# A fused vision-text block: eight gelu slots and a new order of steps, the second norm's scale applied late, query and key products in two column tiles

### What does this kernel compute?

```python
def _layernorm(x, axis=-1, eps=1e-05):
    m = jnp.mean(x, axis=axis, keepdims=True)
    v = jnp.var(x, axis=axis, keepdims=True)
    return (x - m) / jnp.sqrt(v + eps)

# attention (H=8 heads, 16 channels each; q and k use 8)
qkv = group_norm(x @ W_qkv, gn_qkv_scale, gn_qkv_bias)
logits = einsum('bhdi,bhdj->bhij', q, k) + einsum('bhdi,dij->bhij', q, rpe_k) + einsum('bhdi,dij->bhij', k, rpe_q)
attn = softmax(logits, axis=3)
out = group_norm(attn applied to v and to rpe_v, gn_out_scale, gn_out_bias)

# feed-forward (E=8 experts, dff=512)
logits = einsum('btd,de->bte', x, Wg)
top_p, _ = top_k(softmax(logits), 2); top_p = top_p / sum(top_p)
for i in range(2):
    w_in = x * top_p[..., i:i + 1]
    h = gelu(einsum('btd,edf->ebtf', w_in, W1) + b1, approximate=False)
    out = out + einsum('ebtf,efd->btd', h, W2) + b2_sum

# whole
h = concat([tok(x), txt], axis=1)
h = h + attn(layernorm(h)); h = h + ffn(layernorm(h))
```

### What was edited?

- RING is 8 instead of 4, LAG is 4 instead of 3, and the waits of the ring are the same in every step (counts are raised at the start).
- SCHEDULE is a new list. Between "place0" and "bcast" it has 23 "c" instead of 18; three "a" at the end as before.
- The mean of the second norm is subtracted by a product with I - 1/128 instead of by a mean product and a subtraction.
- The second norm's scale is no longer broadcast. Logits come from the centred values; the difference of the top two is multiplied by the scale, and the gate is multiplied by it before the broadcast that it had already.
- The normalization of q and k ("nqk") and that of v ("nv") have places of their own in the list.
- The query and key products write 64 partitions each in column tiles, instead of 128 with zero-padded weights.

```diff
 NF = E * FF // P
-RING = 4
-LAG = 3
+RING = 8
+LAG = 4
 SUM_LAG = 2
...
 _at = 0
-for _n, _w in (("ident", P), ("ones", P), ("g8", P), ("g4", P), ("head", 2 * P), ("mask_bh", BH), ("mask_r", 8), ("mask_q", 8), ("place", HD + HD + HD)):
+for _n, _w in (("ident", P), ("ones", P), ("cen", P), ("g8", P), ("g4", P), ("head", 2 * P), ("mask_bh", BH), ("mask_r", 8), ("mask_q", 8), ("place", HD + HD + HD)):
     CO[_n] = (_at, _w)
...
-EARLY = "txt mean1 var1 bc1 proj gmean gvar gaff".split()
+EARLY = "txt mean1 var1 bc1 proj gmean gvar gaff nqk nv".split()
 OUTPUT = "w2t ot otr ocopy".split()
 SCHEDULE = (
-    "c c c am0 c qs0 c c vt hkeep log0 am1 log1 qs1 log2 am2 log3 qs2 log4 log5 am3 log6 qs3 log7 txt log8 "
-    "qs4 log9 mean1 log10 log11 var1 log12 tr0 tr1 bc1 rel0 c tr2 inv rel1 c tr3 rel2 tr4 rel3 tr5 rel4 tr6 rel5 rel6 "
-    "proj c pv0 c rec0 gmean pv1 c rec1 gvar place0 c place1 gaff c c omean c ovar c c oaff c oh2 c mean2 c var2 c c "
-    "bc2 c gate c c gate2 c c c c bcast w2t xin w2t w2t ot a otr a ocopy hres a"
+    "c qs0 c qs1 vt am0 qs2 c log0 am1 am2 log1 log2 qs3 hkeep log3 log4 log5 am3 log6 log7 log8 txt log9 mean1 log10 log11 qs4 var1 log12 c tr0 c bc1 c tr1 inv rel0 tr2 rel1 tr3 rel2 tr4 rel3 tr5 rel4 tr6 rel5 rel6 proj pv0 gmean rec0 pv1 gvar rec1 place0 c place1 c omean gaff c ovar c c c c c nqk c c oaff c c onorm c oh2 c c mean2 c c var2 c top c c gate c gate2 c c bcast w2t w2t xin w2t nv a a w2t ot a otr ocopy hres"
 ).split()
...
         con=sb("con", [P, NCONST]),
-        wq_z=sb("wq_z", [P, 192]),
-        wk_z=sb("wk_z", [P, 192]),
+        wq_z=sb("wq_z", [P, H * DK]),
+        wk_z=sb("wk_z", [P, H * DK]),
         wv_s=sb("wv_s", [P, P]),
...
             vec = R["vec"]
-            for dst, src in [(R["con"][:, :], a["consts"]), (R["wq_z"][:, 64:128], a["wq"]), (R["wk_z"][:, 64:128], a["wk"]),
+            for dst, src in [(R["con"][:, :], a["consts"]), (R["wq_z"][:, :], a["wq"]), (R["wk_z"][:, :], a["wk"]),
                              (R["wv_s"][:, :], a["wv"]), (vec[:, 0:4], a["gn_in"][:, 0:4]), (vec[:, 4:8], a["gn_in"][:, 4:8]),
...
             vt v_copied tr_ready tr0_copied tr1_copied wm_done pv_done pv_ready inv_part inv_ready rec_done o_part obn omv omean ospread ovar ove orstd oaff_part oaffine
-            onorm h2_ready logits top_done dl_ready e_ready e1_ready p1_ready bcast_ready
+            onorm h2_ready logits top_done dl_ready e_ready e1_ready gap_ready p1_part p1_ready bcast_ready
             xp_done ffn_in xh_done gtmp otmp rel_ready z_ready z2_done g_done hres_done h_kept hs_done w2_done ot_ready o_t os_ready out_done""".split()
...
-            if f >= RING or not is_first(n):
-                eng.wait_ge(sem_, n * NF + f - RING + 1)
+            eng.wait_ge(sem_, n * NF + f + 1)
...
                     pe.wait_ge(S["w2_in"], 16)
-                pe.wait_ge(S["hs_done"], n * NF + f + 1)
+                pe.wait_ge(S["hs_done"], n * NF + f + 1 + RING)
                 mm(yb[:, 0:T2], w2_s[:, f, :], gelu1[:, f % RING, :], start=(f == 0), stop=(f == NF - 1)).then_inc(S["w2_done"], 1)
...
                 src = h[:, :, :].rearrange("p b l -> p (b l)") if k == "1" else h2[:, :]
-                mm(LN[k][0][:, 0:T2], ones, src, start=True, stop=True).then_inc(S["mean" + k], 1)
+                mm(LN[k][0][:, 0:T2], ones if k == "1" else K["cen"], src, start=True, stop=True).then_inc(S["mean" + k], 1)
...
                 m.then_inc(S["var" + k], 1)
+                if k == "2":
+                    for i, a in enumerate(GO):
+                        m = mm(pv[1][0:GW, 8 * i:8 * i + 8], t1[:, a:a + GW], wg_s[:, :], start=True, stop=True)
+                    m.then_inc(S["logits"], 1)
...
                     var_of(s[3], t)
-                elif s in ("bc1", "bc2"):
-                    ps, _, _, rs = LN[s[2]]
-                    pe.wait_ge(S["rstd" + s[2]], t + 1)
-                    broadcast(ps, rs).then_inc(S["rstd_bc" + s[2]], 1)
+                elif s == "bc1":
+                    pe.wait_ge(S["rstd1"], t + 1)
+                    broadcast(misc, rs1).then_inc(S["rstd_bc1"], 1)
                 elif s == "proj":
...
                         for b in range(2):
-                            i = mm(misc[:, c0:c0 + L], wz[:, 64 - 64 * b:192 - 64 * b], e2[:, b * L:(b + 1) * L],
-                                   start=(b == 0), stop=(b == 1))
+                            i = mm(misc[64 * b:64 * b + 64, c0:c0 + L], wz[:, :], e2[:, b * L:(b + 1) * L],
+                                   start=True, stop=True, skip_group_check=True, tile_position=(0, 64 * b))
                     i.then_inc(S["qk_ready"], 1)
...
                     mm(pv[0][:, 0:2], g4, gst_o[:, 3, 0:2], start=True, stop=True).then_inc(S["ovar"], 1)
-                elif s == "gate":
-                    pe.wait_ge(S["x2"], t + 1)
-                    for k, a in enumerate(GO):
-                        m = mm(pv[0][0:GW, 8 * k:8 * k + 8], t2[:, a:a + GW], wg_s[:, :], start=True, stop=True)
-                    m.then_inc(S["logits"], 1)
                 elif s == "bcast":
                     pe.wait_ge(S["p1_ready"], t + 1)
-                    broadcast(pv[0], ep[:, 0:4])
-                    broadcast(pv[1], ep[:, 4:8]).then_inc(S["bcast_ready"], 1)
+                    broadcast(pv[1], ep[:, 4:8])
+                    broadcast(pv[0], ep[:, 0:4]).then_inc(S["bcast_ready"], 1)
...
                 if s == "ot":
-                    dve.wait_ge(S["w2_done"], n * NF + NF)
+                    dve.wait_ge(S["w2_done"], n * NF + NF + RING)
                     dve.wait_ge(S["hres_done"], n + 1)
...
                     dve.wait_ge(S["mean" + k], t + 1)
-                    v.tensor_tensor(V2(delta), src, ps[:, 0:T2], ALU.subtract).then_inc(S["delta" + k], 1)
+                    if k == "1":
+                        v.tensor_tensor(V2(delta), src, ps[:, 0:T2], ALU.subtract).then_inc(S["delta" + k], 1)
+                    else:
+                        v.tensor_copy(V2(delta), ps[:, 0:T2]).then_inc(S["delta" + k], 1)
                     dve.wait_ge(S["delta" + k], t + 1)
...
                     layernorm("var", s[3], t)
-                elif s in ("bc1", "bc2"):
-                    layernorm("bc", s[2], t)
+                elif s == "bc1":
+                    layernorm("bc", "1", t)
                 elif s == "proj":
...
                         v.tensor_tensor(h2[:, bs], h2[:, bs], t2[:, b * LP:b * LP + L], ALU.add).then_inc(S["h2_ready"], 1)
-                elif s == "gate":
+                elif s == "top":
                     dve.wait_ge(S["logits"], t + 1)
...
                     for k in range(4):
-                        v.max(top8[0:GW, k, :], pv[0][0:GW, 8 * k:8 * k + 8]).then_inc(S["top_done"], 1)
+                        v.max(top8[0:GW, k, :], pv[1][0:GW, 8 * k:8 * k + 8]).then_inc(S["top_done"], 1)
                     dve.wait_ge(S["top_done"], t * 4 + 4)
-                    v.tensor_tensor(dl[0:GW, 0:4], top8[0:GW, :, 1], top8[0:GW, :, 0], ALU.subtract).then_inc(S["dl_ready"], 1)
+                    v.tensor_tensor(dl[0:GW, 0:4], top8[0:GW, :, 1], top8[0:GW, :, 0], ALU.subtract).then_inc(S["gap_ready"], 1)
+                elif s == "gate":
+                    dve.wait_ge(S["gap_ready"], t + 1)
+                    dve.wait_ge(S["rstd2"], t + 1)
+                    v.tensor_tensor(dl[0:GW, 0:4], dl[0:GW, 0:4], rs2[0:GW, 0:4], ALU.mult).then_inc(S["dl_ready"], 1)
                 elif s == "gate2":
...
                     dve.wait_ge(S["e1_ready"], t + 1)
-                    v.reciprocal(ep[0:GW, 4:8], dl[0:GW, 4:8]).then_inc(S["p1_ready"], 1)
+                    v.reciprocal(ep[0:GW, 4:8], dl[0:GW, 4:8]).then_inc(S["p1_part"], 1)
+                    dve.wait_ge(S["p1_part"], t + 1)
+                    v.tensor_tensor(ep[0:GW, 4:8], ep[0:GW, 4:8], rs2[0:GW, 0:4], ALU.mult).then_inc(S["p1_ready"], 1)
                 elif s == "bcast":
                     dve.wait_ge(S["bcast_ready"], t + 1)
-                    v.tensor_tensor(V2(t1), V2(t2), pv[1][:, 0:T2], ALU.mult).then_inc(S["xp_done"], 1)
+                    v.tensor_tensor(V2(t2), V2(t1), pv[1][:, 0:T2], ALU.mult).then_inc(S["xp_done"], 1)
                 elif s == "xin":
...
                     dve.wait_ge(S["xh_done"], t + 1)
-                    v.tensor_tensor(x_lo[:, :], V2(t1), x_hi[:, :].bitcast(F32), ALU.subtract).then_inc(S["ffn_in"], 1)
+                    v.tensor_tensor(x_lo[:, :], V2(t2), x_hi[:, :].bitcast(F32), ALU.subtract).then_inc(S["ffn_in"], 1)
                 elif s == "hres":
...
             z = S["setup_dve"]
-            v.memset(wq_z[:, 0:64], 0.0); v.memset(wq_z[:, 128:192], 0.0)
-            v.memset(wk_z[:, 0:64], 0.0); v.memset(wk_z[:, 128:192], 0.0)
             v.memset(q_f[:, :], 0.0); v.memset(k_f[:, :], 0.0).then_inc(z, 2)
...
             dve.sem_inc(S["os_ready"], 2)
+            dve.sem_inc(S["hs_done"], RING)
+            dve.sem_inc(S["w2_done"], RING)
...
```

(10 more changed lines are left out.)

### Where does the old version spend its time?

How to read it: one execution, slowest core, us unless ns; L and a number is a source line. 1 busy time by engine, 2 the same in 40 slices (tenths; PEclk the granted TensorE clock), 3 DMA queues, 4 the chain that set the end, 5 groups by cost and what they waited for, 6 DMA issues and landing times.

```text
span 3409.1 us, 62207 instructions
## 1 busy us (share of the span) xinstructions
PE 3132.8 (92%) x20032; PEld 2577.5 (76%) x20032; DVE 1897.9 (56%) x4113; ACT 1912.9 (56%) x4370; POOL 1421.7 (42%) x1350
## 2 busy tenths in 40 slices
PE   6977999999999999999999999999999999999998
PEld 5866778777777777777777777777777777777776
DVE  4644555555555555555555555555555555555554
ACT  4632555665555556655555566555555665555556
POOL 1001444454434444544344454444444544444446
PEclk9987999999999999999999999999999999999999
DMA  9951110111111001111110011111100111111010
GB/s 203 221 168 42 25 26 5 26 26 25 25 24 26 22 9 26 26 25 25 24 26 16 15 26 26 24 26 24 26 9 22 26 26 24 26 24 26 4 23 5
DMA packets 92173, 121.51 MB, mean 36 GB/s; under 512 B 8414, under 2 KB 86558, under 8 KB 87710
## 3 DMA queue, kind: packets, MB, share of 16 engines
q1 hardware_dynamic: 87714, 118.24, 14.9%
q10 hardware_dynamic: 4432, 2.93, 0.4%
HBM read 106.17 MB, written 14.97 MB: 36 GB/s over the span
## 4 chain that ended last, share of the span: by engine, by line
PE 54%; POOL 15%; issue 15%; DVE 5%; ACT 3%; POOLq 0%; DMA 0%; ACTq 0%; SPq 0%; DVEq 0%
POOL gelu L892 14%; PE bank L518 8%; PE bank L519 8%; PE bank L421 7%; PE bank L563 5%; PE bank L564 5%; PE bank L531 5%; PE bank L545 3%; PE bank L430 3%; PE bank L434 2%; PE bank L431 2%; PE bank L573 2%; PE bank L494 1%; PE bank L462 1%; ACT gelu L819 1%
## 5 line engine op out<-in xcount | busy, mean ns | idle before, releaser
L892 POOL TENSOR_TENSOR gelu<-gelu 128x386 f32<-128x386 f32 x1024 | 1040.3, 1031 | 1034.9 <-ACT gelu L820 1034.6
L819 ACT ACTIVATE gelu<-bank,b_s 128x386 f32<-128x386 f32 x1024 | 596.1, 582 | 805.2 <-DVE gelu L609 783.5
L421 PE MATMUL bank<-gelu,w_s 128*128 128x386 f32 x2048 | 842.0, 498 | 82.7 <-POOL gelu L892 82.7
L609 DVE TENSOR_TENSOR gelu<-bank,ratio 128x386 f32<-128x386 f32 x1024 | 565.8, 556 | 518.0 <-PE bank L434 514.6
L820 ACT ACTIVATE gelu<-gelu,b_s 128x386 f32<-128x386 f32 x1024 | 623.9, 609 | 0.0
L430 PE MATMUL bank<-x_hi,w_hi 128*128 128x386 f32 x1024 | 555.3, 542 | 73.5 <-ACT gelu L819 69.2
L421 PEld LDWEIGHTS bank<-gelu,w_s 128*128 128x128 f32 x2048 | 366.3, 191 | 149.5 <-POOL gelu L892 132.9
L860 ACT ACTIVATE lp<-bank,mx 128x193 f32<-128x193 f32 x800 | 328.9, 418 | 170.6 <-DVE mx L712 170.2
L518 PE MATMUL bank<-k_f,q_bd 128*128 128x193 f32 x1600 | 396.7, 330 | 8.4 <-DVE a_bd L702 8.4
L519 PE MATMUL bank<-rw,a_bd 128*128 128x193 f32 x1600 | 393.8, 328 | 0.0
L430 PEld LDWEIGHTS bank<-x_hi,w_hi 128*128 128x128 f32 x1024 | 194.7, 190 | 239.5 <-ACT gelu L819 140.3
(11 more groups left out here) (132 smaller groups left out, 4343.6 us busy)
## 6 DMA issues: line engine op xcount, KB each, us to landing
a_rep<-u_scratch SPq DMA_DIRECT2D x32, 1600.0 KB, 9.8
xt<-in_x SPq DMA_DIRECT2D x192, 196.0 KB
txt_s<-in_txt SPq DMA_DIRECT2D x32, 128.0 KB, 2.1
u_scratch<-k_f SPq DMA_DIRECT2D x32, 100.0 KB, 2.2
u_scratch<-q_f SPq DMA_DIRECT2D x32, 100.0 KB, 2.2
out<-o_s SPq DMA_DIRECT2D x64, 48.5 KB
out<-o_s SPq DMA_DIRECT2D x64, 48.0 KB
rv<-in_rel_v SPq DMA_DIRECT2D x1, 2624.0 KB, 14.6
```

The costliest lines, as they stand in the source:

```text
L421: mm(yb[:, 0:T2], w2_s[:, f, :], gelu1[:, f % RING, :], start=(f == 0), stop=(f == NF - 1)).then_inc(S["w2_done"], 1)
L609: v.tensor_tensor(gelu2[:, f % RING, :], zb[f % 2][:, 0:T2], ratio[:, :], ALU.mult).then_inc(S["z2_done"], 1)
L819: a(gelu1[:, f % RING, :], zb[f % 2][:, 0:T2], ACT.Gelu, bias=b1_s[:, f:f + 1]).then_inc(S["g_done"], 1)
L892: g.tensor_tensor(gelu1[:, f % RING, :], gelu1[:, f % RING, :], gelu2[:, f % RING, :], ALU.add).then_inc(S["hs_done"], 1)
```

### How long did it take before?

| what | value |
|---|---|
| median of 3 runs | 3409.49 us (3407.18 to 3465.08) |
| the profiled execution, and its span | 3410.88 us, span 3409.1 us |
| mean granted TensorE clock | 0.987 |
| TensorE busy | 3132.8 us, 92% |
| VectorE busy | 1897.9 us, 56% |
| ScalarE busy | 1912.9 us, 56% |
| GpSimd busy | 1421.7 us, 42% |
| TensorE busy between 1000 and 2000 us of the span | 933.41 us |
| two successive MLP steps on TensorE without a wait | start at 1710.13 and 1711.30 us |

### Faster or slower?

New time over old: 0.9317, so faster.

The changed kernel takes 3173.47 us (median of 4 runs, 3172.15 to 3180.46) against 3408.34 us of the kernel before on the same chip. The ratio is 0.9317, 95% interval 0.9298 to 0.9335: 6.8% faster, 235 us, and more than the range of the prediction allowed (3215 to 3345). The profiled execution has a span of 3170.3 us.

A forecast was written before the change was run, and what follows sets the result against it. TensorE was taken to bound the kernel, busy 92% of the span. From 3409 us, 28 (broadcast), 17 (query and key products) and 80 (net waits) gave 3284; with some small waits gone, 3275 us, range 3215 to 3345.

The forecast's parts named there:

- The bound and the direction: Whole kernel: TensorE busy 92% of the span; gain only by removing its work or waits; faster by over 2%, chance 0.87.
- The wait for GpSimd's sums: TensorE stood 82.7 us on these sums; lag of four issues a sum two steps ahead, 65 us expected to go.
- The wait for the second norm's input: TensorE stood 31.3 us there; with steps placed between this input and its mean, 25 us expected to go.
- The packed stretch on ScalarE: First placement to final broadcast, 23 steps for 18: gelus 1.19 us a step, TensorE 1.17; ScalarE wait grows 10 us.
- The rival that was named: Packed stretch at 1.35 us a step, 3.7 us lost in each of 32 turns, 118 us; 3395 us, within 2%, chance 0.10.
- The removed broadcast: Second norm's scale broadcast, 34 of 68.0 us of products; counted as 28 us of TensorE work gone, as ends overlap.
- The column tiles: Query and key products, 54 us together: two column tiles side by side could halve them; 17 us counted.
- the forecast terms (125 us): TensorE time expected to go: 28 us broadcast, 17 us query and key products, about 80 us net of waits.

### Why was the prediction right in direction and wrong in size?

**Cause.** The kernel is bound by TensorE, and the change made it 6.8% faster (3173 us against 3408, ratio 0.9317, interval 0.9298 to 0.9335) mostly by removing TensorE's waits: its idle time fell by 159.5 us of the 239 between the profiled spans, its busy time by 79.3. The largest cause is the new order: with the old order alone put back the kernel took 3295.8 us, 122 us more, as the wait for gelus went from 8.2 to 91.5 us and that for the second norm's input from 3.0 to 44.8. The slots and the lag overlap with it: undone alone they cost 30 us (3203.3 us), put alone into the kernel before they gain 88 (3323.2 us). The single gains therefore do not add up.

**The bound and the direction: right.** TensorE was said to set the time, at 92% busy, and it is now 96% busy. A gain over 2% was forecast with a chance of 0.87.

**The wait for GpSimd's sums: right in kind, a little small.** Forecast was that the longer lag takes 65 of 82.7 us; 82.4 went. With the slots and the lag alone put into the kernel before, 0.2 us of this wait is left, so the lag does it. But it is not the only thing that does it: with four slots and a lag of three put back into the changed kernel, the wait is only 18.0 us, so the rest of the change would have taken most of it as well.

**The wait for the second norm's input: right.** 25 us were forecast from spreading the steps around it, 28.3 went. With the steps spread in this way in the old order (and the value's normalization moved), this wait fell from 44.8 to 3.0 us.

**The packed stretch on ScalarE: this step failed.** The prediction held that 23 MLP steps in a row balance ScalarE (1.19 us a step) against TensorE (1.17) with only two banks between them, and that the wait for gelus grows by 10 us. It fell by 61, from 69.2 to 8.2 us. Two engines of equal pace were read as a cause of waits. From the first placement product to the broadcast of the gates, one turn of the kernel before and one of the changed kernel show:

```profile
1764.27:1796.77 32.50, 28.14 (x154) 20.07 (x154) 19.18 (x53) 21.76 (x42) 21.42 (x22) 1.00 0.25 57
1191.28:1224.76 33.48, 32.61 (x171) 23.41 (x170) 21.76 (x58) 23.73 (x46) 26.80 (x27) 1.00 0.24 55
```

(Columns: window, length, then busy us with instructions of TensorE, its weight loads, VectorE, ScalarE and GpSimd, granted clock, DMA share, GB/s.) With 18 steps TensorE stood 4.4 us of this stretch, with 23 it stands 0.9. TensorE also does the norms' and placement products there, so a step takes 1.46 us on average (33.48 over 23) and ScalarE is 71% busy: the stretch is not balanced. The rival that was named, 1.35 us a step and 118 us lost (it was written as 3395 us, though 3275 and 118 make 3393), had the time of a step too low and still the loss wrong, for TensorE itself is busy in 97% of it.

The old waits for gelus came from single places. In the kernel before, 30 of the 92, one in most turns, are 1.56 us long on average, 47 of the 69.2 us. They stand where the normalization of q, k and v puts four activations ahead of the next gelu on ScalarE:

```profile
1769.44 0.51 ACT L839 ACTIVATE q_f<-bank,gst 128x193 f32<-128x193 f32 x1 [1.53 <-DVE gst L656]
1769.86 0.51 ACT L839 ACTIVATE k_f<-bank,gst 128x193 f32<-128x193 f32 x1
1770.25 0.91 ACT L842 ACTIVATE e<-bank,gst 128x193 f32<-128x193 f32 x2
1771.04 0.59 ACT L819 ACTIVATE gelu<-bank,b_s 128x386 f32<-128x386 f32 x1
...
1771.69 0.44 PE L430 MATMUL bank<-x_hi,w_hi 128*128 128x386 f32 x1 [1.56 <-ACT gelu L819]
```

The prediction named this place, but gave its removal no number of its own, and let the packing outweigh it. In the changed kernel the value's two activations put back behind those of query and key made 3201.2 us, 28 more, with 0.80 us of waits a turn. The other old waits for gelus, 22 us, stand in the opening steps of a turn.

A second run shows what can hold the packed stretch. With VectorE's three small operations of the output norm two steps behind the power's stage instead of seven, the changed kernel took 3224.3 us, 51 more: each operation took 0.8 to 0.9 us instead of 0.15 to 0.19 beside GpSimd's row of sums, and VectorE's next scaling product came late. The kernel before has the long operations too, but no wait of TensorE for a gelu behind them:

```profile
L654 DVE TENSOR_TENSOR gst_o<-gst_o 128x2 f32<-128x2 f32 x32 | 25.2, 789 | 1.1
L656 DVE TENSOR_TENSOR gst_o<-vec,gst_o 128x2 f32<-128x2 f32 x32 | 25.2, 787 | 1.1
```

In the old order such a wait, 1.21 us a turn, opened there once two other gaps had been closed. The prediction had no term for it.

**The removed broadcast: right as work, not shown as time.** Forecast were 28 us of TensorE's time. The row of its products fell by 34.0 us, but with the old form of the norm put back the kernel took 3175.3 us, the same within the interval. The changed kernel has 22.3 us of waits of TensorE for the gate's chain, 2.2 before and with the old form back; one VectorE operation on 97x4 in that chain takes 2.59 us beside GpSimd's sums instead of 0.45. The late scale does not bring this wait by itself: in the run with the old order, which keeps it, the wait is 2.6 us and the same operation takes 0.25 us. The run with the old form also had the gate's steps at other places of the new order, and the late scale was not tried with those, so its worth without the wait is not shown. One MLP step moved from ahead of the gate to ahead of the broadcast took the wait away and brought 33 us of waits for gelus instead: 3186.4 us, 13 slower.

**The column tiles: right in direction, by the trace alone.** 17 us were forecast. The rows of the two products fell from 53.9 to 34.2 us, and from the first of them to the value's product it is 0.81 us a turn now (1185.22 to 1186.03) against 1.32 before (1754.26 to 1755.58), 16 us over 32 turns. Some of it is lost at the ends: the first of them starts 0.32 us behind the product ahead instead of 0.22, and the value's product pair takes 0.92 us instead of 0.81. Less these 0.2 us a turn, about 10 us are left, an estimate. No run undid them, so this is a reading of the trace, not a tested gain. The Trainium skill (TensorE: Matmul & The Clock Gate, Part 3: Packing small matmuls) says that tiles at different places of the array overlap; the trace agrees, with less than a halving.

**What the sum left out.** Waits were priced at their idle time. TensorE's busy time fell by 79.3 us where 45 were forecast, and 32 of them are in the rows of the MLP's first and last product (555.3 to 544.6 and 842.0 to 821.0 us), though no such work was removed. With eight slots and the longer lag alone in the kernel before, TensorE's waits for sums, gelus and the norm's input fell from 273 to 127 in number and its busy time by 34.5 us with the same products, 0.24 us for each wait gone. In the change these waits and the new one at the broadcast are 204 fewer, 48 us by this rough estimate, which is enough for what the forecast of the busy time lacked. Against the forecast terms (125 us) the profiled spans differ by 239: 71 us more from the waits for gelus, 34 from busy time, 17 from the waits for sums, 3 from the norm's input, 20 less for the new wait, and about 8 from small waits.

**What stays open.** The order was tested as a whole only by undoing it, and its parts are not independent: two moves of the new order put into the old one gave only 17 us. How the 122 us divide among its parts is therefore not shown. The opening steps, where the old order shows gaps of 0.52 and 0.76 us a turn, were not tested alone, and neither were the column tiles.

### What carries over to other kernels?

A wait that the profile puts down to an engine at 56% was here not that engine's capacity but a place where its fixed order held it: go back from each gap to the instruction that stood in front, and look for small operations far longer than their kind. The busy sums of a stretch did not tell these gaps. Their lengths are no price either: two gaps expected to give 95 us gave 17, since another opened behind them. A part that takes work off the bounding engine is worth nothing if a chain becomes the next wait; undo each part alone, at the same places of the list, before giving it credit.

### What did the runs show of the hardware?

Small VectorE operations that read SBUF grew here when GpSimd added two SBUF tiles at the same time. An operation of 0.16 us on 128x2 with two SBUF inputs took 0.93 us, about the length of one sum (0.98 us), and an addition on 97x4 took 2.67 us, until the last of three sums had ended. The scaling product, which has one of its two inputs in PSUM, stayed at a mean of 556 to 557 ns before and after. The Trainium skill (SBUF — State Buffer, Who interferes with whom) states that a VectorE instruction with two SBUF inputs contends with a GpSimd instruction that reads SBUF, that a copy or tensor_scalar in a two-port mode contends as well, and that the later one is blocked until the other has finished. The trace agrees for the operations with two inputs. For the addition, which has one input, it shows more: in the changed kernel it was not let in between the first and the second or the second and the third sum (median 2.67 us), while in the kernel before the same operation took a median of 0.46 us beside a row of four sums, with the gate's steps moved one step earlier it took 1.03 us and was done after the first of three, and with the old order put back it took a median of 0.25 us beside a row of seven or eight. What decides between these is not shown.
